# Six gate products one step later, three broadcast pieces asked for later, and the x1 transposes inside the next projection

### What is the reference?

```python
x = x + xattn(layernorm(x), ctx, Wq, Wkv, Wout)      # ends in out @ Wout.T
x = x + recurrence(layernorm(x), B, C, D)            # x1 -> B -> scan -> C
x = x + ffn(layernorm(x))

def ffn(x):
    thought = layer_norm(x)[:, -1, :] @ agg_w + agg_b          # 32 rows
    for _ in range(4):                                         # the four steps
        t = layer_norm(thought) 
        thought = thought + gelu(t @ d1_w + d1_b) @ d2_w + d2_b
    broadcast = (thought @ bc_w + bc_b)[:, None, :]
    gate = sigmoid(x @ gate_w + gate_b)                        # all 1,024 rows
    return layer_norm(x + gate * broadcast)
```

### What was edited?

`FIRST[3]` goes from 96 to 90: six gate products fewer in step 2 and six more in step 3, where their spread over the pieces is counted anew by `gates_after`. `BC_AT` changes, so that the second to fourth piece of bc_w are asked for behind streamed pieces 25, 28 and 31 and no longer behind 21, 23 and 26. For tiles 2 to 7 the transposes of x1n of the tile before come after the first four of the eight contractions of the projection's left half, not ahead of them.

```diff
-        BC_AT = [11, 21, 23, 26]
+        BC_AT = [11, 25, 28, 31]
...
-        FIRST = [8, 42, 66, 96, 123]
+        FIRST = [8, 42, 66, 90, 123]
...
             for g in range(2, G):
+                project(g, 0, first)
                 transpose_x1n(g - 1)
-                project(g, 0)
+                project(g, 0, second)
                 inputs(g - 1)
                 project(g, 1)
                 outputs(g - 1, False)
```

### What did one profiled run look like?

The page is one execution under the profiler, slowest core; times in us unless marked ns, Lnnn a source line. Parts: engine busy times, 40 slices in busy tenths (PEclk is TensorE's granted clock), DMA queues, the critical chain, the costliest instruction groups (busy, mean ns, idle before and its releaser), DMA issues. The chain is left out here.

```text
span 672.3 us, 12973 instructions
## 1 busy us (share of the span) xinstructions
PE 652.7 (97%) x5696; PEld 342.9 (51%) x5696; DVE 319.8 (48%) x666; ACT 96.7 (14%) x164; POOL 78.4 (12%) x93
## 2 busy tenths in 40 slices
PE   9999999999999999999998999999999999989996
PEld 4488888864555545554555333433433442333442
DVE  2796558741875587556756611020121102101897
ACT  2302001213320000000002111111011101100221
POOL 1020010000013330233123000000000000030222
PEclk9999999999999999999999999999999999999999
DMA  8960000034149331031129999999999998999723
GB/s 343 413 228 1 3 2 1 1 152 195 65 137 439 145 126 37 26 126 63 60 78 399 355 404 423 413 367 411 361 402 374 349 385 330 412 402 411 292 118 125
DMA packets 28856, 157.57 MB, mean 234 GB/s; under 512 B 3744, under 2 KB 4992, under 8 KB 15488
## 3 DMA queue, kind: packets, MB, share of 16 engines
q1 hardware_dynamic: 24624, 147.73, 55.8%
q10 hardware_dynamic: 4176, 9.01, 3.6%
HBM read 144.67 MB, written 12.06 MB: 233 GB/s over the span
## 5 line engine op out<-in xcount | busy, mean ns | idle before, releaser
L1711 PE MATMUL ps<-mem 128*32 128x512 f32 x1024 | 131.8, 597 | 1.7 <-ACT mem L594 1.7
L1597 PE MATMUL ps<-mem 128*128 128x512 f32 x256 | 113.5, 594 | 0.0
L1420 PE MATMUL ps<-mem 128*128 128x256 f32 x448 | 100.2, 382 | 0.0
L594 ACT ACTIVATE mem<-ps 128x512 f32<-128x512 f32 (+1 forms) x83 | 45.6, 560 | 366.6 <-PE ps L1378 228.4
L1420 PEld LDWEIGHTS ps<-mem 128*128 128x128 f32 x448 | 84.1, 190 | 12.4 <-issue 1.0
L1392 PE MATMUL ps<-mem 128*128 128x512 f32 x192 | 86.5, 598 | 0.0
L1257 DVE TENSOR_TENSOR mem<-ps,mem 128x512 f32<-128x512 f32 x16 | 11.1, 691 | 140.7 <-PE ps L1711 140.7
L1597 PEld LDWEIGHTS ps<-mem 128*128 128x128 f32 x256 | 47.1, 190 | 52.5 <-issue 52.1
L1831 PE MATMUL ps<-mem 128*32 128x256 f32 x1024 | 66.2, 384 | 5.7 <-DMA mem<-in_L_ffn_d_w_dram 5.7
L515 POOL TENSOR_TENSOR mem<-mem 128x1 f32<-128x1 f32 (+3 forms) x26 | 18.9, 725 | 391.9 <-DVE mem L1230 189.0
L1819 PE MATMUL ps<-mem 128*32 128x512 f32 x512 | 63.9, 593 | 0.0
(11 more groups left out here) (163 smaller groups left out, 519.3 us busy)
## 6 DMA issues: line engine op xcount, KB each, us to landing
mem<-in_L_ffn_d_w_dram SPq DMA_DIRECT2D x85, 1024.0 KB, 8.2
mem<-in_x_dram SPq DMA_DIRECT2D x2, 2048.0 KB, 19.1
mem<-in_xT_dram SPq DMA_DIRECT2D x2, 2048.0 KB, 25.2
mem<-in_WqT_dram SPq DMA_DIRECT2D x4, 1024.0 KB, 24.4
mem<-in_WoT_dram SPq DMA_DIRECT2D x1, 4096.0 KB, 12.5
mem<-in_x_dram SPq DMA_DIRECT2D x8, 512.0 KB, 3.4
mem<-in_L_ffn_agg_w_dram SPq DMA_DIRECT2D x4, 1024.0 KB, 7.7
mem<-in_L_ffn_gate_w_dram SPq DMA_DIRECT2D x1, 4096.0 KB, 18.7
```

The lines of the kernel that those rows point to most:

```text
L594: return nc.scalar.activation(dst, src, ACT.Copy)
L1420: last = nc.tensor.matmul(to, w[:, k, :], xs[:, k, :], start=k == 0, stop=k == QUAD - 1)
L1597: last = nc.tensor.matmul(bank(2 + n), oT[:, g, k, :], woT[:, k, n * BANK:(n + 1) * BANK], start=(k == 0), stop=(k == KD - 1))
L1711: last = nc.tensor.matmul(bank(4 + n)[r, :], zT[:, k, r], gw[:, k, n * BANK:(n + 1) * BANK], start=(k == 0), stop=(k == KD - 1))
```

### How fast was the old version?

| what | value |
|---|---|
| time, median of 3 | 674.85 us (673.64 to 675.92) |
| time of the profiled execution | 674.09 us |
| its span in the profile | 672.3 us |
| TensorE (PE) matmul busy | 652.7 us, 97% |
| VectorE (DVE) busy | 319.8 us, 48% |
| ScalarE (ACT) busy | 96.7 us, 14% |
| main DMA queue q1 | 147.73 MB, 55.8% of 16 engines |

### What was predicted before the run?

TensorE was taken to bound the kernel nearly everywhere, with only its idle time to win: 674.85 - 4.5 (step 3 waits) - 1.3 (second stage) + 1.0 (new waits) = about 670.0 us, range 667.8 to 673.6.

### What happened to the run time?

The kernel now needs 1.1% less time.

The kernel takes 667.06 us after the change (665.93 to 668.57, four executions) against 674.93 us before (673.64 to 675.92, four): a ratio of 0.9885, 95% interval 0.9863 to 0.9908, or 7.9 us less.

What follows compares the result with a forecast made beforehand.

Steps and rivals of the forecast that it cites:

- the thought loop: Steps 2 and 3, gate products and bc_w order: 4.5 us of waits saved, 1 us of new waits allowed.
- the stalls: Late in step 3, waits at pieces 25, 26 and 29: 1.36 + 1.81 + 1.37 = 4.5 us go, no more.
- a wait that was left out: End of step 2, 0.83 us for the copy of zT: the prediction has no term for it.
- the allowance: Step 2, which loses 5.1 us of cover: 1 us allowed for new waits.
- The transposes: Second stage, x1n transposes after the projection's first half: about six of eight waits vanish, 1.3 us.
- The bound itself: Step 2's queue: 20.4 MB need 48 us at 425 GB/s, against about 50 us of TensorE work; fits narrowly.
- The late bc_w pieces: Last bc_w piece now comes behind piece 31, needed several us later: no wait expected; in the slower case 3 to 4 us.
- the order: Step 3, later bc_w requests: two 1 MB transfers fewer before pieces 25 and 26, one before 29, about 2.5 us each.

### Why was the prediction right in direction and short in size?

**The main cause.** Most of the gain is the six gate products moved from step 2 to step 3. With that edit alone the kernel took 668.71 us, ratio 0.9891, about 7 us less where the whole change gave 7.9 us. Arithmetic isn't saved; it is put where TensorE had to stand still. In step 3 the DMA queue had to bring four extra 1 MB pieces of bc_w besides the 18 streamed ones and set the pace late in the step, moving 409 GB/s with the DMA engines busy throughout from 600 to 612 us while TensorE waited. In step 2 it had room: TensorE waited for no piece there, and at its end, from 559.8 to 563.4 us, the queue fell to 96 GB/s, as its next request waited for TensorE to free a slot of the ring. With the products alone moved, step 2 fell from 59.24 to 52.03 us without a wait for a piece, while step 3 grew by 2.0 us only.

**The step that failed.** The prediction priced the thought loop at 4.5 us of stalls in step 3, "and no more", less 1.0 us for new waits in step 2: 3.5 us. With both edits of that loop and the transposes as before, the kernel took 668.84 us, ratio 0.9890 (0.9851 to 0.9929), about 7.4 us less. Three terms were short there by about 1 us each in the traces: the stalls, a wait that was left out, and the allowance. The transposes, forecast at 1.3 us, were the fourth. No one term carries the miss.

**The size of the stall was read too small.** The forecast took 4.5 us, the sum of three idle times of 1.36, 1.81 and 1.37 us in step 3, at starts of 601.16, 604.04 and 611.49 us. The groups between them in the timeline of PE before (a group is a run of matmuls of one line):

```profile
598.75 1.04 PE L1711 MATMUL ps<-mem 128*32 128x512 f32 x8
...
605.75 1.78 PE L1711 MATMUL ps<-mem 128*32 128x512 f32 x8
607.36 1.04 PE L1831 MATMUL ps<-mem 128*32 128x256 f32 x16
...
609.08 1.04 PE L1831 MATMUL ps<-mem 128*32 128x256 f32 x16
```

From the start of one group to the next, at a normal spacing of 0.86 us, the loss was larger: 1.55, 2.02 and 1.55 us at the three waits, and 0.85 and 0.75 us more in the two groups behind the second, which ran while the granted clock averaged 0.64 and 0.79 of full speed. That is 6.7 us. After the change one wait of 1.28 us, counted the same way, is left: 5.4 us gone against 4.5 forecast.

**A wait was overlooked.** Before, a gate tile ended with the last piece of step 2, and the next tile's first product followed its transposes at once and waited 0.83 us for ScalarE's copy of the transposed tile. The timeline of PE before:

```profile
553.44 1.09 PE L1378 MATMUL ps<-mem 128*128 128x128 f32 x8
555.36 1.92 PE L1711 MATMUL ps<-mem 128*32 128x512 f32 x16 [0.83 <-ACT mem L594]
```

With 90 products at the step's end the tile ends inside step 3 with a piece between, and that wait, 0.9 us from start to start (1.92 us where 1.02 is usual behind such transposes), is gone. The prediction put it at nothing. Step 2's fall of 7.2 us is six products (5.2 us), a group of transposes (1.1 us) and this wait.

**The allowance for step 2 wasn't needed.** One microsecond was allowed for new waits, since the forecast gave the queue 48 us for its bytes against about 50 us of TensorE work. Step 2 measured 52.0 us and had none; the queue ran at a mean of 394 GB/s there after the change, 375 before. The bound itself was near the truth: with fifteen products moved, step 2 took 47.6 us, with 1.95 us of waits in it, where nine products less than 52.0 us would be 44.3; the queue moved 411 GB/s and the kernel took 672.07 us. The late bc_w pieces cost nothing, as forecast: after the change TensorE doesn't wait for them, and the time from step 3's end on is 53.8 us before and after. The Trainium skill, DMA: Bandwidth & Descriptors, section Bandwidth, lists 425 GB/s for one 16 MB load on a single core; the trace before agrees, with six slices of 418 to 430 GB/s from 574 to 596 us, shortly ahead of step 3's waits.

**What the order does was misjudged.** The prediction held that one or two transfers of about 2.5 us less in front of pieces 25, 26 and 29 outweigh each wait, so that later requests and added work would act on the same 4.5 us, either enough. Neither was enough. With only the three requests for bc_w pieces moved the kernel took 673.73 us, 2.2 us less by the ratio: the waits before pieces 25 and 26 went, and one of 2.97 us came up before piece 29, where the queue is only one transfer better off. Of the 6.7 us of stalls, 4.7 us stayed. The products alone left 2.3 us, before pieces 28 and 29. That fits a queue that is behind for a whole stretch and owes the sum of its bytes, not the piece that happens to stand in front.

Whether the two edits overlap, as the prediction had it, stays open. With both, the kernel took 668.84 us, not less than the 668.71 us with the products alone. But in the traces step 3 with both is 2.3 us shorter than with the products alone, or 1.0 us in the trace of the whole change, and the requests alone took 2.0 us from it: there the gains nearly add up.

**The transposes were worth more than their waits.** Forecast were 1.3 us from six waits of about 0.21 us. A tile's cycle, from one group of transposes to the next, went from 22.04 to 21.62 us, as two starts in the timeline of PE before and then two of after show:

```profile
310.81 1.09 PE L1378 MATMUL ps<-mem 128*128 128x128 f32 x8 [0.21 <-DVE mem L806]
...
332.85 1.09 PE L1378 MATMUL ps<-mem 128*128 128x128 f32 x8 [0.21 <-DVE mem L806]
```

```profile
313.20 1.04 PE L1378 MATMUL ps<-mem 128*128 128x128 f32 x8
...
334.82 1.04 PE L1378 MATMUL ps<-mem 128*128 128x128 f32 x8
```

So a cycle lost 0.42 us by each wait, twice what was listed. One wait for a VectorE copy, ahead of the product with B of tile 2, grew from 1.00 to 1.43 us, so the stage gained 2.1 us in the trace. With this edit alone the kernel took 672.45 us, ratio 0.9966 (0.9941 to 0.9990).

**The sum.** 5.4 us in step 3, 0.9 us at the tile's end and 2.1 us in the second stage are 8.4 us, close to the 7.9 us of the medians. The profiled execution shows 5.5 us because its stretch through step 0, of the same code, took 85.92 us against 83.67 before, and the time ahead of the second stage 0.6 us more. In the seven traces of this study that stretch took 83.67 to 85.92 us, before's being the shortest; between before and after the longer waits for streamed pieces (1.1 us listed against 2.6) make up most of it. Whether the queue there takes back what the second stage won, or only varies from one execution to the next, wasn't settled: the edit of the transposes alone measured 2.3 us by the ratio, but with 1.0 us more in that stretch in its trace, and on top of the other two edits it gave 0.3 us by the ratios and 1.8 us by the medians (667.06 us against 668.84). Open is also how much of the 2.1 us of the second stage, and of the 1.0 to 2.3 us that the later requests still give in the traces once the products are moved, survives in the median: the gains of the three edits, taken alone, add up by the ratios to about 12 us, more than the whole change gave, and the intervals are too wide to share it out.

### What carries over to other kernels?

Work that can stand anywhere, like these gate products, belongs where the queue is behind, and the step that gives it up has to stay above the time that its own bytes need. Price a wait on TensorE from start to start of the groups around it, and look at the granted clock behind it; in the waits counted here the listed idle time was always less than the loss. Reordering a queue that is behind moved the wait here; what shortened the sum of the waits was the one transfer taken out ahead of the last wait, 2.0 us in the trace, and the work put in.

### What did the runs show of the hardware?

The granted clock fell after quite short idle times, and not each time. Late in step 3, waits of 1.36 and 1.81 us before the change brought it to 0.64 of full speed from 603 to 606 us, which cost 1.6 us by the starts of the groups; one wait of 2.97 us, with the requests alone moved, to 0.55 from 609 to 612 us. The group behind the first wait alone, of 1.36 us, still took its usual 1.07 us, as did those behind single waits of 1.46 to 1.56 us in step 0 of five of the traces. Two waits of 0.99 and 0.89 us, with the products alone moved, left the clock at 1.00. At the start of the third stage every trace has the same two waits of 0.8 to 1.0 us close together; in one of seven the clock fell to 0.63 behind them and 16 gate matmuls took 3.60 us, in the others 1.92 or 1.93 us at 1.00:

```profile
361.51 1.06 PE L1378 MATMUL ps<-mem 128*128 128x128 f32 x8 [0.92 <-ACT mem L712]
363.42 3.60 PE L1711 MATMUL ps<-mem 128*32 128x512 f32 x16 [0.84 <-ACT mem L594]
```

These are from the timeline of PE with the requests alone moved. That execution's stretch through step 0, 85.68 us, holds this loss.
